# Rank rows of four mixes spread over the row groups by transfers within SBUF in place of selection matmuls and copies

**Profile.** How to read it: one execution, slowest core, us unless ns; L and a number is a source line. 1 busy time by engine, 2 the same in 40 slices (tenths; PEclk the granted TensorE clock), 3 DMA queues, 4 the chain that set the end, 5 groups by cost and what they waited for, 6 DMA issues and landing times.

```text
span 1765.9 us, 29859 instructions
## 1 busy us (share of the span) xinstructions
PE 1672.4 (95%) x10368; PEld 1240.4 (70%) x10368; DVE 1500.1 (85%) x2357; ACT 1075.1 (61%) x2121; POOL 1393.3 (79%) x978
## 2 busy tenths in 40 slices
PE   2789999999999999999999999999999999999974
PEld 1567777777777777777777777777777777777742
DVE  1598988988898899888899888989988898998881
ACT  3346666666665666666667666666766666676443
POOL 2488888888888888888888888888888888888740
PEclk9799999999999999999999999999999999999987
DMA  6154455544445544444554444555444455544420
GB/s 218 36 110 92 103 122 121 110 90 87 96 104 122 121 109 92 86 95 105 121 121 105 89 85 96 111 121 121 105 90 87 94 111 121 121 104 88 82 64 24
DMA packets 166835, 180.27 MB, mean 102 GB/s; under 512 B 18912, under 2 KB 151584, under 8 KB 166560
## 3 DMA queue, kind: packets, MB, share of 16 engines
q1 hardware_dynamic: 152864, 142.72, 39.9%
q0 software_dynamic: 5120, 18.88, 3.6%
q10 hardware_dynamic: 8704, 16.78, 2.6%
HBM read 27.31 MB, written 16.78 MB: 25 GB/s over the span
## 4 chain that ended last, share of the span: by engine, by line
PE 86%; DMA 3%; POOL 3%; DVE 3%; ACT 2%; issue 2%; SPq 0%; POOLq 0%; DVEq 0%; ACTq 0%
PE W L859 35%; PE W L1027 13%; PE W L1040 7%; PE O L1011 7%; PE W L939 5%; PE R L859 4%; PE W L866 4%; PE W L909 3%; DMA h<-in_tok,idx_u 2%; PE W L991 2%; PE W L1049 1%; POOL kv L425 1%; PE W L999 1%; PE W L887 1%; PE W L876 1%
## 5 line engine op out<-in xcount | busy, mean ns | idle before, releaser
L425 POOL TENSOR_TENSOR kv<-vB,kT 128x512 f32<-128x512 f32 x512 | 642.5, 1279 | 77.5 <-DVE state L806 72.1
L806 DVE TENSOR_TENSOR_SCAN state<-DK,state,kv 128x256 f32<-128x256 f32 x1024 | 692.9, 730 | 5.0 <-POOL kv L425 2.5
L415 POOL TENSOR_TENSOR mx<-mx,xT 128x1024 f32<-128x1024 f32 x160 | 348.6, 2179 | 42.5 <-DVE mx L780 42.5
L816 DVE TENSOR_TENSOR state<-state,R 128x1024 f32<-128x1024 f32 x256 | 306.1, 1206 | 0.0
L780 DVE TENSOR_TENSOR mx<-W,delta 128x512 f32<-128x512 f32 x320 | 211.1, 677 | 58.0 <-PE W L939 57.3
L1027 PE MATMUL W<-wo_s,yT 128*128 128x512 f32 x512 | 236.1, 605 | 12.9 <-POOL yT L447 12.6
L859 PE MATMUL W<-mx,wg_s 128*128 128x256 f32 x1024 | 234.9, 382 | 0.0
L859 PE MATMUL W<-mx,wv_s 128*128 128x256 f32 x1024 | 233.7, 381 | 0.0
L859 PEld LDWEIGHTS W<-mx,wg_s 128*128 128x128 f32 x1024 | 189.6, 190 | 36.4 <-issue 13.2
L859 PEld LDWEIGHTS W<-mx,wv_s 128*128 128x128 f32 x1024 | 189.5, 190 | 25.4
L1027 PEld LDWEIGHTS W<-wo_s,yT 128*128 128x128 f32 x512 | 97.1, 199 | 108.5 <-issue 93.2
(11 more groups left out here) (111 smaller groups left out, 2937.5 us busy)
## 6 DMA issues: line engine op xcount, KB each, us to landing
vB<-vT SPq DMA_DIRECT2D x1024, 128.0 KB
out_h<-h ACTq DMA_DIRECT2D x32, 512.0 KB, 5.1
state<-in_wx SPq DMA_DIRECT2D x1, 1280.0 KB, 8.7
wv_s<-in_wv SPq DMA_DIRECT2D x1, 1024.0 KB, 13.4
state<-in_w_ffn_t SPq DMA_DIRECT2D x1, 1024.0 KB, 15.1
state<-in_w_ffn SPq DMA_DIRECT2D x1, 1024.0 KB, 18.0
h<-in_tok,idx_u POOLq DMA_INDIRECT x64, 4.8
wg_s<-in_wg SPq DMA_DIRECT2D x1, 1024.0 KB, 8.5
```

The source lines that it names most:

```text
L415: nc.gpsimd.tensor_tensor(m, m, xT[:, n.off % 2, :, 1:TB + 1], ALU.add).then_inc(p_add, 1)
L425: nc.gpsimd.tensor_tensor(kv[:, v % KVRING, :, :], vB[:, u % VRING, :, :], kT[:, j.off % 2, :, :], ALU.mult)\
L806: ins = nc.vector.tensor_tensor_scan(state[:, v, hh, 1:TB + 1], d_t[:, hh, :], kv[:, v % KVRING, hh, :], state[:, v, hh, 0:1], ALU.mult, A ...
L816: nc.vector.tensor_tensor(s, s, R[:, :].rearrange("p (m a t) -> p m a t", m=1, a=HH).to_broadcast([P, 2, HH, TB]), ALU.mult)\
```

**Starting point.**

- time, median of 3 (lowest to highest): 1765.39 us (1765.36 to 1767.48)
- the profiled execution: its own time, its span: 1767.63 us, 1765.9 us
- busy share of the span: TensorE, VectorE, GpSimd, ScalarE: 95%, 85%, 79%, 61%
- matmuls: 10368
- chain that ended last, share of TensorE: 86%
- transfers issued by SyncE from `vT` to `vB`: 1024, of 128 KB each

**Computes.**

```python
delta = jnp.pad(x[:, :-1], ((0, 0), (1, 0), (0, 0))) - x
z = jnp.tanh((x + delta * mu_x) @ Wx1).reshape(Bn, Ln, 5, RLO)      # RLO = 32, 512 channels
mus = jnp.einsum('blnr,nrd->blnd', z, Wx2)
mr, mw, mk, mv, mg = (mus[:, :, i] for i in range(5))
r = (x + delta * mr) @ Wr
w = jnp.tanh((x + delta * mw) @ Ww1) @ Ww2 + bw
k = (x + delta * mk) @ Wk
v = (x + delta * mv) @ Wv
g = (x + delta * mg) @ Wg
# then the scan S = S * decay + k v, its output normed per head, gated, and projected by Wo
```

**Patch.** The matmuls of `pe_zr`, the copies of `act_zr` and the constant `rank_sel` go. High and low part lie side by side in one tile `z0`, and SyncE sends, for each of the four mixes, two transfers from `z0` to `zs`: one fills partitions 0 to 63 with every high row twice, the other 64 to 127 with every low row twice. The rows of a weight's high and low part then alternate row by row in place of groups of 32 rows, so `wx2` is laid out anew for these mixes and split by the sign of the row number's parity. `SCHEDULE` is a new list: the new stage `sp_z` stands among SyncE's spreads, and the order of most engines differs. Around the mixes TensorE's order was `pe_z`, `pe_pg 1`, `pe_zr 0`, `pe_zr 1`, `pe_bs`, `pe_agT`, `pe_mus 0`; it is now `pe_z`, `pe_proj 4`, `pe_pg 1`, `pe_mus 0`. VectorE's `dv_zl` stands between the scans 4 and 5 of the block before, in both.

```diff
-NC_MU, NC_U, NC_BW, NC_GW, NC_GB, NC_FB, NC_LOW = 0, 4, 6, 8, 12, 16, 20
+NC_MU, NC_U, NC_BW, NC_GW, NC_GB, NC_FB, NC_LOW, NC_ODD = 0, 4, 6, 8, 12, 16, 20, 21
...
-        z0_high = sb("z0_high", [P, TB], F32R)
-        z0_low = sb("z0_low", [P, TB], F32R)
+        z0 = sb("z0", [P, 2, TB], F32R)
...
+            def spread_z(n, m):
+
+                if n.off > 0:
+                    filled(sp, n + -1, f"mu{MIXES.index(m)}b")
+                sp.wait_ge(v_zl, n.times(1, 1))
+                for part in range(2):
+                    sp.dma_start(zs[part * GLO:(part + 1) * GLO, m, :].bitcast(F32),
+                                 z0[m * RLO:(m + 1) * RLO, part:part + 1, :].bitcast(F32).to_broadcast([RLO, 2, TB])).then_inc(z_in[m], 16)
+
+            whole_run({"sp_z": spread_z, "sp_spread": spread})
...
             def z_tanh(n, _):
 
                 if n.off > 0:
-                    filled(act, n + -1, "zr1")
+                    for m in range(4):
+                        act.wait_ge(z_in[m], n.times(32))
                     filled(act, n + -1, "mu3b")
                 w = filled(act, n, "z")
-                nc.scalar.activation(z0_high[:, :], w[:, 0:TB], ACT.Tanh)
+                nc.scalar.activation(z0[:, 0, :], w[:, 0:TB], ACT.Tanh)
                 nc.scalar.activation(zs[:, MIX_G, :], w[:, TB:2 * TB], ACT.Tanh).then_inc(a_z, 1)
                 act.wait_ge(a_z, n.times(2, 1))
                 nc.scalar.activation(w[:, :], w[:, :], ACT.Tanh).then_inc(a_z, 1)
-
-            def z_rows(n, i):
-                if n.off > 0:
-                    filled(act, n + -1, ("mu4b", "mu2b")[i])
-                take(n, f"zr{i}", zs[:, 2 * i:2 * i + 2, :], lambda w: w[:, :].rearrange("p (m t) -> p m t", m=2))
...
                 dve.wait_ge(c_w, 1)
-                nc.vector.scalar_tensor_tensor(wx2_s[:, :, :], wx2_s[:, :, :].bitcast(F32), low_w[:, 0:1], wx2_in, ALU.mult, ALU.add)\
-                    .then_inc(c_w, 1)
+                for m, low in ((slice(0, MIX_G), vec_s[:, NC_ODD:NC_ODD + 1]), (slice(MIX_G, MIX_G + 1), low_w[:, 0:1])):
+                    ins = nc.vector.scalar_tensor_tensor(wx2_s[:, m, :], wx2_s[:, m, :].bitcast(F32), low, wx2_in[:, m, :],
+                                                         ALU.mult, ALU.add)
+                ins.then_inc(c_w, 1)
...
-                nc.vector.tensor_tensor(z0_low[:, :], w[:, 0:TB], z0_high[:, :].bitcast(F32), ALU.subtract).then_inc(v_zl, 1)
+                nc.vector.tensor_tensor(z0[:, 1, :], w[:, 0:TB], z0[:, 0, :].bitcast(F32), ALU.subtract).then_inc(v_zl, 1)
...
-            def spread_z(n, i):
-
-                pe.wait_ge(v_zl, n.times(1, 1))
-                if first(n) and i == 0:
-
-                    pe.wait_ge(c_rank, 2)
-                    pe.wait_ge(c_w, 2)
-                w, f = fill(n, f"zr{i}")
-                for g in range(2):
-                    at = 2 + 4 * (2 * i + g)
-                    nc.tensor.matmul(w[:, g * TB:g * TB + TB], rank_sel[:, at:at + 4, :].rearrange("p q r -> p (q r)"), z0_high[:, :],
-                                     start=True, stop=False)
-                    ins = nc.tensor.matmul(w[:, g * TB:g * TB + TB], rank_sel[:, at - 2:at + 2, :].rearrange("p q r -> p (q r)"), z0_low[:, :],
-                                           start=False, stop=True)
-                ins.then_inc(f, 1)
-
             def mus(n, a):
                 m = MIXES[a]
                 if m == MIX_G:
                     emptied(pe, n, "z")
                 else:
-                    emptied(pe, n, f"zr{m // 2}")
+                    pe.wait_ge(z_in[m], n.times(32, 32))
+                if first(n) and a == 0:
+                    pe.wait_ge(c_w, 2)
...
+    odd_rows = np.where(np.arange(P) % 2 == 1, -1.0, 0.0).astype(np.float32)[:, None]
+    rank_rows = np.asarray(L0_attn_Wx2).transpose(1, 0, 2).reshape(RLO, 5 * D)
...
-        "wx1": L0_attn_Wx1, "wx2": np.tile(np.asarray(L0_attn_Wx2).transpose(1, 0, 2).reshape(RLO, 5 * D), (P // RLO, 1)), "wr": L0_attn_Wr, "ww1": L0_attn_Ww1,
+        "vecs": np.concatenate([columns(L0_attn_mu_x), columns(L0_attn_bonus), columns(L0_attn_bw)] + gn + [columns(L0_ffn_bias), low_rows, odd_rows], axis=1),
+        "wx1": L0_attn_Wx1, "wx2": np.concatenate([np.tile(np.repeat(rank_rows[:, :4 * D], 2, axis=0), (2, 1)), np.tile(rank_rows[:, 4 * D:], (P // RLO, 1))], axis=1), "wr": L0_attn_Wr, "ww1": L0_attn_Ww1,
```

More of the change, by code:

```diff
@@ new lines @@
+    ("dv_prod", 5, -21), ("pe_ffn", 0, -12), ("act_s2", 0, -27), ("gp_kv", 6, -25), ("sp_z", 2, -12), ("dv_scan", 15, -21),
+    ("pe_ffn", 1, -12), ("dv_prod", 6, -21), ("act_k", 0, -25), ("gp_kv", 7, -25), ("dv_prod", 7, -21),
+    ("sp_spread", 10, -13), ("pe_var", 0, -11), ("act_xT", 1, -24), ("dv_yl", 0, -22), ("gp_gate", 0, -26),
+    ("pe_fT", 0, -12), ("dv_yl", 1, -22), ("act_v", 0, -25), ("sp_z", 3, -12), ("gp_gather", 0, -23), ("dv_ob", 0, -21),
+    ("pe_fT", 1, -12), ("dv_gate", 0, -20), ("act_n2", 0, -27), ("gp_add", 0, -24), ("dv_ob", 1, -21), ("pe_z", 0, -9),
@@ new lines @@
+    ("sp_spread", 11, -13), ("act_v", 1, -25), ("dv_scan", 0, -20), ("pe_proj", 4, -10), ("gp_kv", 8, -25),
+    ("dv_scan", 1, -20), ("act_mx0", 0, -24), ("sp_z", 0, -12), ("dv_scan", 2, -20), ("pe_pg", 1, -10), ("gp_add", 1, -24),
+    ("dv_out", 0, -22), ("act_yT", 0, -27), ("pe_mus", 0, -9), ("dv_out", 1, -22), ("sp_spread", 12, -13),
+    ("gp_kv", 9, -25), ("act_yT", 1, -27), ("dv_scan", 3, -20), ("pe_wo", 0, -11), ("dv_on", 0, -21), ("gp_kv", 10, -25),
+    ("act_th", 0, -25), ("sp_spread", 13, -13), ("pe_mus", 1, -9), ("dv_scan", 4, -20), ("dv_zl", 0, -19),
@@ new lines @@
+    ("act_d", 0, -25), ("gp_kv", 11, -25), ("pe_red", 0, -10), ("dv_scan", 5, -20), ("sp_spread", 14, -13),
+    ("act_sq", 0, -26), ("gp_add", 2, -24), ("dv_prod", 0, -20), ("pe_agT", 0, -8), ("dv_scan", 6, -20), ("act_f", 0, -27),
+    ("pe_proj", 0, -9), ("sp_spread", 15, -13), ("gp_kv", 12, -25), ("dv_prod", 1, -20), ("dv_mus", 0, -19),
+    ("act_f", 1, -27), ("pe_lora", 0, -8), ("gp_add", 3, -24), ("dv_mus", 1, -19), ("sp_spread", 0, -12),
+    ("act_rg", 0, -26), ("pe_w2", 0, -9), ("dv_gate", 1, -20), ("gp_kv", 13, -25), ("dv_scan", 7, -20), ("pe_bs", 0, -10),
@@ new lines @@
+    ("act_c", 1, -25), ("sp_spread", 1, -12), ("dv_h2", 0, -21), ("gp_kv", 14, -25), ("pe_mus", 2, -9), ("dv_mus", 2, -19),
+    ("act_store", 0, -27), ("dv_mus", 3, -19), ("gp_kv", 15, -25), ("sp_spread", 2, -12), ("pe_wo", 1, -11),
+    ("act_c", 2, -25), ("dv_agl", 0, -18), ("pe_mus", 3, -9), ("dv_ruk", 0, -20), ("gp_bonus", 0, -25), ("act_z", 0, -24),
+    ("sp_spread", 3, -12), ("dv_lora", 0, -18), ("pe_proj", 1, -9), ("gp_delta", 0, -23), ("dv_lora", 1, -18),
+    ("act_y", 0, -26), ("dv_prod", 2, -20), ("pe_xT", 0, -8), ("sp_spread", 4, -12), ("act_c", 3, -25), ("gp_add", 4, -24),
@@ new lines @@
+    ("dv_scan", 8, -20), ("pe_xT", 1, -8), ("dv_mus", 4, -19), ("act_th", 1, -25), ("gp_mix0", 0, -23),
+    ("sp_spread", 5, -12), ("dv_mus", 5, -19), ("pe_pv", 0, -9), ("dv_prod", 3, -20), ("act_agT", 0, -23),
+    ("gp_kv", 0, -24), ("pe_mus", 4, -9), ("dv_scan", 9, -20), ("sp_spread", 6, -12), ("act_c", 0, -24), ("dv_h2", 1, -21),
+    ("gp_kv", 1, -24), ("pe_pv", 1, -9), ("dv_mus", 6, -19), ("act_t2", 0, -24), ("sp_spread", 7, -12), ("pe_pg", 0, -9),
+    ("dv_mus", 7, -19), ("gp_sq", 0, -25), ("dv_scan", 10, -20), ("act_ew", 0, -24), ("pe_yT", 0, -11),
@@ L74 @@
+    ("dv_scan", 11, -20), ("gp_kv", 2, -24), ("sp_z", 1, -11), ("act_bs", 0, -25), ("dv_scan", 12, -20), ("pe_yT", 1, -11),
+    ("gp_kv", 3, -24), ("dv_scan", 13, -20), ("act_s1", 0, -23), ("pe_red", 1, -10), ("sp_spread", 8, -12),
+    ("dv_scan", 14, -20), ("gp_kv", 4, -24), ("dv_mus", 8, -19), ("act_n1", 0, -23), ("pe_red", 2, -10), ("dv_mus", 9, -19),
+    ("sp_spread", 9, -12), ("gp_kv", 5, -24), ("act_xT", 0, -23), ("pe_red", 3, -10), ("dv_prod", 4, -20),
 ]
@@ L176, in tower_kernel @@
         bt_s = sb("bt_s", [P, D], F32R)
-        vec_s = sb("vec_s", [P, 21])
+        vec_s = sb("vec_s", [P, 22])
         ident = sb("ident", [P, P])
-        rank_sel = sb("rank_sel", [P, 18, RLO], F32R)
         low_z = sb("low_z", [P, 1])
@@ L223, in tower_kernel @@
         bt_in = state_flat[:, (2 * KD + 5) * D + KD * NH:(2 * KD + 6) * D + KD * NH]
-        zeros = state_flat[:, (2 * KD + 6) * D + KD * NH:(2 * KD + 6) * D + KD * NH + 18 * RLO].rearrange("p (q r) -> p q r", q=18)
         wf = state_flat[:, 0:KD * D].rearrange("p (k n) -> p k n", k=KD)
@@ L258, in tower_kernel @@
         c_w = sem("shift_weight_split")
-        c_rank = sem("rank_selection_set")
         c_v = sem("value_weight_centred")
@@ L283, in tower_kernel @@
         p_bv = sem("bonus_done")
+        z_in = [sem(f"rank_rows_spread{m}") for m in range(4)]
         vb_in = [sem(f"v_spread{i}") for i in range(VRING)]
@@ L350, in spread @@
                         .then_inc(vb_in[slot], 16)
-            whole_run({"sp_spread": spread})
+            def spread_z(n, m):
[6 more added lines that the diff above has]
```

(15 more changed lines are left out.)

**Estimate beforehand.** TensorE's stream was taken to bound the kernel: 1765.4 us, less 36 for the removed matmuls, plus 3 for VectorE's load and the pipeline's start and end, gave 1732 us, range 1718 to 1750.

**Effect.** The kernel now needs 3.1% more time.

The changed kernel took 1820.03 us (median of 4 executions, 1814.33 to 1826.66) against 1766.43 us before (1765.36 to 1768.53): a ratio of 1.0309, 95% interval 1.0282 to 1.0335. It is 54 us slower, where 33 us faster was forecast.

The account below looks back on a forecast made before the run.

Parts of the forecast that it names:

- TensorE bounds the kernel: From 900 to 1200 us TensorE's matmuls cover 299.97 of 300 us at full granted clock; VectorE is busy for 271.
- The eight selection matmuls: Matmuls spreading the rank rows, removed from each block: 1.13 us of TensorE's stream a block, 36 us over 32 blocks.
- The 3 us put down for VectorE and for the start and end: Microseconds given back by VectorE's higher load and the pipeline's start and end, counted as 3 us.
- VectorE's load, forecast at 93%: VectorE's load was to rise from 90% to about 93% of the shorter period.
- The first mix's rows are hidden behind two stages of TensorE: Rows land at 917.2 to 918.7 us; a projection and the gate projection's second half cover TensorE until about 920.
- The data for the later mixes come well ahead: Rows for the mixes after the first were claimed to arrive well ahead; no arrival time was given.
- 1.7 to 2.7 us: Profile latencies for transfers of 32 and 256 KB, used to estimate landing of the 128 KB a mix needs.
- The strongest way to the other side: First mix's rows land 4 us late on SyncE's queue; TensorE stalls about 2.5 us a block, 80 us, giving 1809 us.
- A slower time: The whole kernel slower by over 0.2%: chance 0.09, against 0.87 for faster by over 0.2%.
- the margin of 1 to 2 us: Time to spare between the landing of the first mix's rows and TensorE reaching that mix.

**Why the prediction was wrong.**

The forecast was 1732 us, 33 us faster; the kernel took 1820 us, 54 us slower than before. Point by point:

- TensorE bounds the kernel: right. It was busy for 300 of 300 us in the middle, and in the changed kernel every other engine does less in such a stretch, too.
- The eight selection matmuls take 1.13 us of TensorE's stream in a block, 36 us in all: somewhat high. In the new order the stretch around them is 0.95 us shorter without them (4.51 and 3.56 us), which makes 30 us. Of these 24 us, 0.76 us a block, reach the time: with the old matmuls in the new order the kernel took 1764.3 us, with the transfers, all ahead of the value spreads, 1739.8 us. That is 8 us above the forecast sum of 1732 us even with every row in time. The 3 us put down for VectorE and for the start and end were not measured by themselves; VectorE's load, forecast at 93% (by the forecast's own numbers 92%), was 92% from 900 to 1200 us in that run.
- The first mix's rows are hidden behind two stages of TensorE: right. They were issued at 944.3 us in one block, and TensorE ran from its gate half into their matmuls at 948.2 us without a wait.
- "The data for the later mixes come well ahead": this is the step that failed. The second mix's rows were issued 4.1 us behind the first's, after four value transfers of 128 KB, and took 5.6 us to land, where 1.7 to 2.7 us had been read from transfers at the start of the kernel, when no value spread ran. The page of the kernel before had 4.8 us for the gather and 5.1 us for the store, which run in the middle. The median of all row transfers was 3.0 us, the longest 7.0. TensorE waited for them in 28 blocks between 120 and 1650 us, 50 us in all. The forecast worked out no arrival for these rows.
- That wait cost more than its own length, which no term of the sum held. The granted clock fell to 0.84 over the 10.5 us around one wait, and 16 matmuls behind it took 1.85 us instead of 1.01; in windows of 300 us from 300 to 1500 us it was 0.97 to 0.99, where the kernel before had 1.00 from 100 to 1600 us.
- The strongest way to the other side was late rows, a stall of 2.5 us in each block: right in kind and nearly in size (2.4 us in the block shown, 1.8 us a block on average with 50 us over 28), though it named the first mix, and its 1809 us (which leaves out the 3 us) is near the 1820 measured, in part by luck: it held no clock term. A slower time got a chance of 9%; the margin of 1 to 2 us had been worked out for the first mix alone and with latencies of transfers at the start.

The main cause of the measured outcome is the wait for the second mix's rows, sent in the middle of the value spreads and the gather while the DMA engines were 0.87 busy. Moving the same eight transfers ahead of the spreads, with no other engine's order changed, took the kernel from 1820.0 to 1739.8 us: they then landed in 2.1 us at a DMA share of 0.31, and the wait and the low clock were gone. Letting TensorE compute from rows it already had, without the wait but with all the transfers, gave 1750.2 us, and leaving out the transfers as well 1748.0 us, so their load costs next to nothing but through the wait. The new order with the old matmuls took 1764.3 us, so the order of the other stages isn't the cause either.

The account for one block: the matmuls removed -0.8 us, the idle time before the rows +1.8 us, and the rest of the measured +1.85 us (53.25 less 51.40 us), 0.9 us, by difference. A granted clock of 0.98 in a block of 53 us means 53 x 0.02 = 1.1 us of work lost, an estimate from the middle windows that agrees with this rest. One block shows it directly: from the start of the second mix's matmuls to the start of those on `bt_s` TensorE ran the same work in 960.23 - 954.83 = 5.40 us behind the wait and in 967.34 - 963.16 = 4.18 us where the rows had been sent first, 1.2 us less.

```profile
954.83 0.74 PE L919 MATMUL W<-zs,wx_s 128*128 128x256 f32 x4 [2.40 <-DMA zs<-z]
960.23 0.51 PE L881 MATMUL W<-bt_s,agT_s 64*128 64x512 f32 x2
```

```profile
963.16 1.03 PE L917 MATMUL W<-zs,wx_s 128*128 128x256 f32 x4
967.34 0.49 PE L879 MATMUL W<-bt_s,agT_s 64*128 64x512 f32 x2
```

Where the loss didn't go away by mending one wait, it moved. With only the second mix's rows ahead of the spreads the kernel took 1766.4 us: no wait for rank rows, but 29.5 us of waiting for the gathered token rows. These waits, 1.0 us each, left the granted clock at 1.00 from 900 to 1200 us. In the block shown of the changed kernel the store of a finished block is issued at 940.1 us, the gather at 947.4 and 948.7, and the rank rows from 944.3 to 956.2, among the value spreads. The trace of before shows this already: the DMA engines were 0.87 and 0.90 busy from 912 to 916 and from 916 to 920 us, at a mean of 0.49 over the window from 900 to 1200 us. These were the numbers to look at for a transfer that starts at 915.5 us.

```profile
912.00:916.00 4.00, 4.00 (x39) 2.98 (x30) 4.00 (x8) 2.51 (x6) 3.20 (x4) 1.00 0.87 175
916.00:920.00 4.00, 4.00 (x26) 3.24 (x25) 3.56 (x6) 2.87 (x7) 4.00 (x4) 1.00 0.90 224
```

What stays open: which part of the load held the second mix's rows up, the value spreads or the gather, which took 34.6% of the DMA engines' time while the rows were on their way; no run moved one without the other. And whether the 4.1 us between the issues of the first and second mix would alone have made TensorE wait. With a landing in 2.1 us the second mix's last part, on its way at 949.2 us, would have been there at 951.3, before TensorE was through at 952.4 us; by these numbers it would not, but this was not run by itself.

**What to carry to other kernels.**

When matmuls and copies are replaced by transfers, take the latency from the stretch in which they will run: look at the DMA share of those few microseconds, not at the mean, and work out the arrival for every consumer, the later ones above all. Transfers that an engine waits for are issued ahead of bulk ones with slack; here their place in one queue was worth 80 us, while issuing them from ScalarE, on its queue and a little later, made it worse by 46 us. A wait in front of TensorE can cost more than its length: here 50 us of waits, up to 3.4 us each, came with 80 us of loss, as the clock behind them was slower, while waits of 1.0 us in another run left it at 1.00.

**What the runs showed of the hardware.**

- The same 64 KB transfer within SBUF, issued by SyncE, took 2.1 us (2.1 to 2.3) from issue to landing with the DMA engines 0.31 busy, 5.6 us at 0.87, and 6.4 us from ScalarE's queue at 0.94.
- The gather of a block's token rows by GpSimd moved 0.59 of the 1.42 MB in the 6.4 us at 0.87 and took 34.6% of the DMA engines' time.
- An idle time of TensorE of 2.4 us was followed by matmuls at half speed, 1.85 us for 16 where 1.01 us is the length at the full granted clock. Idle times of 1.0 us in each block, in the run with only the second mix's rows ahead, left the granted clock at 1.00.
- Issuing a transfer holds SyncE for about 0.6 us (8 in 5.04 us), so four value transfers ahead of one delay its issue by 2.8 us even before they load the DMA engines.
